# A gated graph network on one core: half of step 2 moved into the slots' ticks, and step 4 beside the scatter

### What does this kernel compute?

```python
msg_base = relu(edge_attr @ W1.T + b1) @ W2.T + b2      # (50000, 64), once
h = x
for _ in range(4):
    msg = msg_base * h[j]
    agg = segment_sum(msg, i, num_segments=100000)
    h = gru_cell(agg, h)          # r, z = sigmoid, n = tanh, h = (1-z)*n + z*h
out = layernorm(x + h)            # over the 64 features
```

### What was edited?

Stage A keeps step 1 of all 98 tiles but step 2 of every second tile only: 147 units. The other half of step 2 becomes 98 dense units of 512 nodes at the head of the ticks' list, so 490 dense units run instead of 392, the last 74 of them after the slots' last tick. The normalisation of the slots is no longer a loop behind the ticks: from tick 402 on, a pair of groups is taken every three ticks, with one Newton iteration of 16 columns for the pair. The scatter does not wait for all dense results: the sync engine counts the stored step 4 tiles in `c_done`, and before each pair GpSimd waits for the number that the pair's last target needs; the 25 numbers are read into its registers before the gathers of step 4. The sync engine stores x[target] (`store_xi`) one group a unit instead of two in five, 46 ahead of the loop instead of 35. x is loaded into three buffers and turned one unit earlier.

```diff
 def a_units():
-    units = [(1, 0)]
-    for j in range(1, A_TILES):
-        units += [(1, j), (2, j - 1)]
-    return units + [(2, A_TILES - 1)]
+    units = [(1, 0), (1, 1), (1, 2), (2, 0)]
+    for j in range(4, A_TILES + 2, 2):
+        units += [(1, i) for i in (j - 1, j) if i < A_TILES] + [(2, j - 2)]
+    return units
+
+def dense_units():
+    units = [(2, j) for j in range(B_TILES) if j // 2 % 2 == 1]
+    return units + [(3, j) for j in range(B_TILES)] + [(4, j) for j in range(B_TILES)]
...
-ROW_AT = 37
-ROW_STEP = 45
-XI_BEFORE = 35
+ROW_AT = 12
+ROW_STEP = 43
+XI_BEFORE = 46
 PAUSE = 8
+NORM_AT = 402
...
+        DENSE_TICKS = ND + 13
+        TICKS = max(len(TICK) + 4, DENSE_TICKS, NORM_AT + 3 * PAIRS + 1)
+
+        def center_at(tick):
+            p, r = divmod(tick - NORM_AT, 3)
+            g = 2 * p + r
+            return g if p >= 0 and r < 2 and g < GROUPS else None
+
+        def newton_at(tick):
+            p, r = divmod(tick - NORM_AT, 3)
+            return p if r == 2 and 0 <= p < PAIRS else None
...
@@ sync: stage A
+                if xi_at < GROUPS:
+                    store_xi(xi_at)
+                    xi_at += 1
...
-                if n % 5 in (0, 2) and xi_at < GROUPS:
-                    store_xi(xi_at)
-                    xi_at += 1
...
@@ sync: ticks
+                q, due = divmod(tick - 13 - NB, 4)
+                if 0 <= q < B_TILES // 4 and due == 0:
+                    if q >= 1:
+                        for m in range(4 * (q - 1), 4 * q):
+                            dense_stored(NB + m)
+                        sp.sem_inc(S["c_done"], 4)
+                    for m in range(4 * q, 4 * q + 4):
+                        store_dense(NB + m)
...
@@ gpsimd
+                        pool.wait_ge(S["need_set"], 1)
+                        stored_by = [pool.value_load(need[P - 1:P, pair_groups(p)[-1]:pair_groups(p)[-1] + 1], min_val=1, max_val=B_TILES)
+                                     for p in range(PAIRS)]
...
-            for b in range(NYB):
-                pool.wait_ge(d_stored[b], 16 * len(range(b, HALVES, NYB)))
             last_node = pool.to_reg(N - 1)
             for g in range(GROUPS):
+                if g % 2 == 0:
+                    pool.wait_ge(S["c_done"], stored_by[g // 2])
+                    pool.sem_inc(S["y_begun"], 1)
                 pool.wait_ge(S["l_y"], g + 1)
...
@@ vector: ticks
+            def newton_s(p):
+                groups = pair_groups(p)
+                for g in groups:
+                    dve.wait_ge(S["l_square"], g + 1)
+                    nc.vector.tensor_reduce(var_s[:, g % 2 * GT:g % 2 * GT + GT], v3(sq_n[g % 2], GT), AX_X, ALU.add).then_inc(S["l_var"], 1)
+                w = GT * len(groups)
+                for n in range(NEWTON_OPS):
+                    newton(n, S["l_newton"], p * NEWTON_OPS, S["l_var"], groups[-1] + 1, var_s[:, 0:w], newton_s_tiles, w)
...
+                if tick >= NORM_AT:
+                    norm_s(tick)
...
-            for g in range(GROUPS + 1):
-                if g < GROUPS:
-                    center(g)
-                if g >= 1:
-                    scale(g - 1)
```

More of the change, by code:

```diff
@@ L51 @@
 NEWTON_OPS = 4 + 3 * NEWTON
-HALVES = 2 * GROUPS * STEPS
 GALL = GROUPS * STEPS
+PAIRS = (GROUPS + 1) // 2
 EARLY = 12224
@@ L94, in gnn_program @@
     UI = {u: n for n, u in enumerate(UA)}
+    DU = dense_units()
+    DI = {u: m for m, u in enumerate(DU)}
+    ND = len(DU)
+    NB = ND - B_TILES
     with ExitStack() as ctx:
@@ L123, in gnn_program @@
         nt2 = sb("nt2", [P, 16])
+        newton_b_tiles = (vhalf, rstd, nt1, nt2)
+        var_s = sb("var_s", [P, 16])
+        newton_s_tiles = tuple(sb(f"newton_s{i}", [P, 16]) for i in range(4))
+        rstd_s = newton_s_tiles[1]
+        need = sb("need", [P, GROUPS], I32)
         msgb = sb("msgb", [P, TILES * HID])
@@ L203, in gnn_program @@
         h_c = [carve(GW) for b in range(2)]
+        xi_n = [carve(GW) for b in range(3)]
+        sum_n = [carve(GT) for b in range(2)]
+        sq_n = h_c
         carve, at = carver(dense, DENSE)
-        x_t = [carve(GW) for b in range(2)]
+        x_t = [carve(GW) for b in range(3)]
         xm_st = [carve(GT * XROW) for b in range(2)]
@@ L240, in gnn_program @@
         sq_b = [carve(BW) for b in range(2)]
[L241 to L244, removed]
         psum = ctx.enter_context(nc.psum_tensor("psum", [P, 8 * 4 * P], F32))
@@ L260, in gnn_program @@
             "ones_ready", "ones_used", "split_step", "counted", "s8_ready", "prefixed", "map_step", "map_set",
-            "x_loaded0", "x_loaded1", "x_turned", "x_turn_copied", "xm_ready", "xm_stored0", "xm_stored1",
+            "x_loaded0", "x_loaded1", "x_loaded2", "x_turned", "x_turn_copied", "xm_ready", "xm_stored0", "xm_stored1",
             "gr_ready", "gn_ready", "gz_ready", "r_ready", "z_ready", "pre_ready", "n_ready", "diff_ready", "gated", "h_ready",
@@ L271, in gnn_program @@
             "xi_loaded0", "xi_loaded1", "xi_loaded2", "l_resid", "l_sum", "l_center", "l_square", "l_var", "l_newton", "l_y", "y_put",
+            "need_step", "need_set", "c_done", "y_begun",
         ):
@@ L320, in d_loads @@
         def d_loads(m):
-            return sum(1 if i < B_TILES else 2 for i in range(m % 4, m + 1, 4))
+            return sum(1 if i < NB else 2 for i in range(m % 4, m + 1, 4))
         TICK = []
@@ L333, in slot_at, with pair_groups @@
             return TICK[tick] if 0 <= tick < len(TICK) else None
+        DENSE_TICKS = ND + 13
[7 more added lines that the diff above has]
+            return p if r == 2 and 0 <= p < PAIRS else None
+        def pair_groups(p):
+            return range(2 * p, min(2 * p + 2, GROUPS))
         def half_of(a, b):
@@ L404, in load_x @@
                 rows, parts = tile_rows(x, j, A_TILES, 1024)
-                sp.dma_start(x_t[j % 2][0:parts, :], rows).then_inc(S[f"x_loaded{j % 2}"], 16)
-            load_x(0)
-            load_x(1)
+                sp.dma_start(x_t[j % 3][0:parts, :], rows).then_inc(S[f"x_loaded{j % 3}"], 16)
+            for j in range(3):
+                load_x(j)
             while xi_at < XI_BEFORE:
@@ L414, in _ @@
                     j = UA[n][1]
[L415 to L420, removed]
+                    if j + 3 < A_TILES:
+                        sp.wait_ge(S["x_turned"], j + 1)
+                        sp.wait_ge(S["xm_ready"], j + 1)
+                        load_x(j + 3)
+                if xi_at < GROUPS:
+                    store_xi(xi_at)
+                    xi_at += 1
+                if 1 <= n and n - 1 < NA and UA[n - 1][0] == 1:
+                    j = UA[n - 1][1]
                     sp.wait_ge(S["xm_ready"], j + 1)
@@ L470, in store_state, with dense_stored @@
                 sp.dma_start(slot_rows(slot_table[t + 1], g), h_c[G % 2]).then_inc(S[f"hc_stored{G % 2}"], 16)
+            def dense_stored(m):
+                sp.wait_ge(d_stored[m % NYB], 16 * uses(m, NYB))
             def load_dense(m):
-                j = m % B_TILES
+                step, j = DU[m]
                 if m >= 4:
                     sp.wait_ge(S["b_turned"], m - 3)
[L476 to L484, removed]
+                if (step - 1, j) in DI:
+                    dense_stored(DI[step - 1, j])
+                if m - 4 >= NB:
+                    sp.wait_ge(S["b_gn"], m - 3)
+                rows, parts = tile_rows(table[step - 1], j, B_TILES, 512)
+                sp.dma_start(d_in[m % 4][0:parts, :], rows).then_inc(S[f"d_loaded{m % 4}"], 16)
+                if step == STEPS:
                     rows, parts = tile_rows(x, j, B_TILES, 512)
@@ L488, in store_dense, with load_xi @@
             def store_dense(m):
-                j = m % B_TILES
-                if m < B_TILES:
+                step, j = DU[m]
+                if step < STEPS:
                     sp.wait_ge(S["b_rows"], m + 1)
-                    rows, parts = tile_rows(table[3], j, B_TILES, 512)
+                    rows, parts = tile_rows(table[step], j, B_TILES, 512)
                 else:
-                    sp.wait_ge(S["b_scaled"], m - B_TILES + 1)
+                    sp.wait_ge(S["b_scaled"], m - NB + 1)
                     rows, parts = tile_rows(out, j, B_TILES, 512)
                 sp.dma_start(rows, y_b[m % NYB][0:parts, :]).then_inc(d_stored[m % NYB], 16)
+            def load_xi(g):
+                if g >= 3:
+                    sp.wait_ge(S["l_resid"], g - 2)
+                sp.dma_start(xi_n[g % 3], slot_rows(slot_x, g)).then_inc(S[f"xi_loaded{g % 3}"], 16)
             load_state(0)
@@ L501, in _ @@
                 load_dense(m)
-            for tick in range(len(TICK) + 4):
+            for tick in range(TICKS):
                 k = slot_at(tick - 3)
@@ L509, in _ @@
                     load_mask(k // 2 + 1)
-                if tick + 3 < HALVES:
+                if tick + 3 < ND:
                     load_dense(tick + 3)
-                if 4 <= tick < B_TILES + 4:
```

(165 more changed lines are left out.)

### What did one profiled run look like?

How to read it: one execution, slowest core, us unless ns; L and a number is a source line. 1 busy time by engine, 2 the same in 40 slices (tenths; PEclk the granted TensorE clock), 3 DMA queues, 4 the chain that set the end, 5 groups by cost and what they waited for, 6 DMA issues and landing times.

```text
span 4121.5 us, 57411 instructions
## 1 busy us (share of the span) xinstructions
PE 3088.5 (75%) x14759; PEld 2095.5 (51%) x14759; DVE 3328.8 (81%) x8434; ACT 2188.7 (53%) x4853; POOL 2794.8 (68%) x2757
## 2 busy tenths in 40 slices
PE   5679699999997888888888889999989998400000
PEld 3432244444445666666666777777777776300000
DVE  7899767777777888878888889999989999899500
ACT  1210178888875666666666666666666665311000
POOL 7777706777707777757777577666377666577777
PEclk8689899999998999999999999999999999855555
DMA  7963867777745666656655556566554444322100
GB/s 98 123 76 50 85 166 205 217 214 213 219 150 132 151 145 148 143 129 150 146 145 142 141 150 153 146 155 153 141 139 127 130 127 113 78 63 62 37 20 18
DMA packets 693005, 535.89 MB, mean 130 GB/s; under 512 B 432080, under 2 KB 563419, under 8 KB 692685
## 3 DMA queue, kind: packets, MB, share of 16 engines
q1 hardware_dynamic: 604877, 431.59, 42.0%
q0 software_dynamic: 87808, 100.64, 13.2%
HBM read 315.80 MB, written 218.81 MB: 130 GB/s over the span
## 4 chain that ended last, share of the span: by engine, by line
DVE 19%; POOL 16%; PE 11%; issue 10%; ACT 2%; DMA 0%; DVEq 0%; ACTq 0%; POOLq 0%
POOL early L551 11%; POOL out_dram L610 5%; PE psum L753 2%; PE psum L770 2%; DVE early L1283 1%; DVE dense L1339 1%; DVE nt L1374 1%; PE psum L777 1%; DVE dense L1351 1%; PE psum L789 1%; PE psum L790 1%; DVE early L1320 1%; DVE nt L1372 1%; PE psum L739 1%; ACT early L909 1%
## 5 line engine op out<-in xcount | busy, mean ns | idle before, releaser
L551 POOL DMA_INDIRECT early<-table,src_row x1176 | 1212.2, 1031 | 574.5 <-issue 367.6
L753 PE MATMUL psum<-gate_w,early 128*128 128x256 f32 x3136 | 755.0, 384 | 0.8 <-DVE early L1295 0.8
L753 PEld LDWEIGHTS psum<-gate_w,early 128*128 128x128 f32 x3136 | 576.1, 194 | 66.1 <-DVE early L1295 1.3
L551 POOL DMA_INDIRECT early<-xm,src_node x392 | 413.1, 1054 | 222.6 <-issue 119.2
L704 PE MATMUL psum<-dense,gate_pair 128*128 128x512 f32 x1176 | 544.3, 599 | 5.3 <-DVE dense L1247 3.1
L551 POOL DMA_INDIRECT early<-edge_rows,edge_idx x392 | 374.0, 954 | 250.8 <-issue 232.5
L1295 DVE TENSOR_TENSOR_SCAN early<-early,psum 64x512 f32<-64x512 f32 x392 | 496.0, 1265 | 25.4 <-PE psum L739 24.3
L610 POOL DMA_INDIRECT out_dram<-msgb,rep_idx x392 | 399.6, 1019 | 152.8 <-issue 126.7
L551 POOL DMA_INDIRECT msgb<-x_dram,early x392 | 391.3, 998 | 119.3 <-issue 119.0
L770 PE MATMUL psum<-dense,gate_pair 128*128 128x256 f32 x1568 | 424.3, 393 | 60.3 <-ACT dense L915 60.1
L770 PEld LDWEIGHTS psum<-dense,gate_pair 128*128 128x128 f32 x1568 | 281.6, 190 | 157.6 <-ACT dense L915 127.4
(11 more groups left out here) (183 smaller groups left out, 6694.0 us busy)
## 6 DMA issues: line engine op xcount, KB each, us to landing
early<-run_mask SPq DMA_DIRECT2D x196, 256.0 KB
dense<-table SPq DMA_DIRECT2D x390, 128.0 KB
table<-dense SPq DMA_DIRECT2D x194, 256.0 KB, 2.3
table<-early SPq DMA_DIRECT2D x147, 256.0 KB
early<-table SPq DMA_DIRECT2D x147, 256.0 KB
xm<-dense SPq DMA_DIRECT2D x98, 260.0 KB, 4.1
table<-dense SPq DMA_DIRECT2D x195, 128.0 KB
dense<-x_dram SPq DMA_DIRECT2D x195, 128.0 KB
```

The costliest lines, as they stand in the source:

```text
L551: pool.indirect_dma_start(out=o, out_offset=None, in_=rows, in_offset=bass.IndirectOffsetOnAxis(ap=idx, axis=0)).then_inc(s, 16)
L753: mm = nc.tensor.matmul(slot_gates[k % 2][:, u, :], X[k % 2][:, u * P:(u + 1) * P], gate_w[:, :], start=False, stop=(u == 3), skip_group_c ...
```

### What were the times without the change?

| | before |
|---|---|
| median of 3 runs | 4115.44 us (4113.56 to 4116.35) |
| profiled execution, its own time / span | 4123.57 us / 4121.5 us |
| busy: PE / VectorE (DVE) / ScalarE (ACT) / GpSimd (POOL) | 75% / 81% / 53% / 68% |
| 392 gathers of sorted edge rows (L551): busy + idle before them | 374.0 + 250.8 us |
| 392 scatters (L610): busy + idle before them | 399.6 + 152.8 us |

### What was expected?

The prediction took three successive stretches to set the end: stage A paced by PE, the slots' ticks, and the tail with the scatter. It summed 4115 - 160 - 45 + 49 to about 3955 us, between 3890 and 4015.

### Did it help?

The edit saved 4.4% of the run time.

| | before | after |
|---|---|---|
| median | 4115.9 us (4 runs, 4113.56 to 4123.6) | 3936.12 us (4 runs, 3929.82 to 3944.74) |
| ratio to before, 95% interval | | 0.9564 (0.9547 to 0.9582) |
| span of the profiled execution | 4121.5 us | 3942.9 us |

The account below looks back on a forecast made before the run.

Parts of the forecast that it names:

- Stage A: First stretch, 1,024-node units at a pace set by PE: 147 units instead of 196, 160 us saved.
- The 147 units: Stage A's remaining units: 4.0 us each (an estimate) instead of 3.87, 588 us together.
- The earlier x[target] stores: Sync queue, stage A: storing x[target] earlier was to cost 10 us.
- The slots' ticks: Second stretch, ticks that carry slots: about 40 us saved in the text, 45 in the sum.
- the ticks at about -3 us: 416 slot ticks: some 30 us saved by exchanging units, less 20 for normalisation and 10 for reading counts.
- the earlier start of the scatter: End of the slots' ticks: the scatter starts about seven ticks earlier, -42 us.
- The tail: Third stretch, scatter with 74 step 4 units and normalisation beside it: 575 us instead of 526, 49 lost.
- the base: Tail before the change: the scatter ran alone for 526 us.
- The tick of 6.3 us: Tail tick without slots but with three more us of normalisation: about 6.3 us, 62 of them.
- the tick without normalisation: Tail tick without slots or normalisation: 3.8 us, 25 of them.
- the last scatters: End of the tail: they wait for the counts and end some 25 us after ticks taking about 550 us.
- The strongest way to be slower: Dense-only tail: PE's granted clock falls to half, 87 ticks at about 8 us, end near 4170 us; slower overall 0.03.

### Why was the prediction right?

The prediction said 3955 us, between 3890 and 4015; measured were 3936. It added up three stretches of the span; they missed by about +9, -17 and -15 us, so the sum is closer than some of the terms inside it, as told below.

**The main cause.** The change moved dense work from stage A, where it lay alone on the path, to beside the scatter, under which PE had been idle for its whole 526 us. Neither half gives that by itself. With the move alone (the scatter held back until every dense result was stored) the kernel took 4388.55 us in one run, 1.068 times the kernel before it, because GpSimd stood idle for 511.6 us until the moved work was done and only then scattered. With the overlap alone (all of step 2 back in stage A) it took 4093.6 us, 0.9963 of before, because nothing was left to run beside the scatter. With both it took 3936.12 us, 0.9564 of before.

**Stage A: forecast -160 us, measured -150.6** (first scan at 1119.8 instead of 1270.4 us). Two errors nearly cancelled, and that was luck. The 147 units were put at 4.0 us each, for the extra turning and copying of x. From the end of the standstill to the last unit they take (1104.3 - 552.6)/145 = 3.8 us, with PE 92% busy; before, behind a shorter standstill, it was (1255.8 - 522.4)/193 = 3.8 us too, so the extra work cost nothing that shows. The earlier x[target] stores were put at 10 us; they cost nearly 40. Twenty-three stores issued one behind the other took 67 us (before, 13 took 36), and stage A's first `xm` store stood behind them, so that the gap between two units grew from 16.1 to 53.1 us. That standstill was the mis-sized term. It is still the better trade: with the stores spread as before, the units ended at 1062.0 instead of 1104.3 us, but the gathers of the sorted rows, 500 us in a row that start behind the last store, ended at 1123.8 instead of 1064.6, and the kernel took 3961.22 us (0.9645 of its before, against 0.9564).

**The slots' ticks: forecast about -45 us in the sum (its text says 40), measured -61.7** (first scan to first scatter). Here too two terms missed in opposite directions. The forecast had the ticks at about -3 us (-33 for 98 cheap units in place of 74 dear ones and 24 empty places, +20 for the normalisation, +10 for the 25 register loads) and the earlier start of the scatter at -42. From the first scan to the last the ticks took 2318.4 us instead of 2302.2, which is 16 longer. With all of step 2 back in stage A, so without the exchange of units, they took 2340.2: that puts the exchange at about -22, and normalisation and register loads (14.5 us in the trace) at about +38 together. The start of the scatter moved by 78 us, from 16 us behind the last scan to 62 us ahead of it. The forecast counted seven ticks of six us; these seven take nearly 9 us each, as its own sum for the tail had them, and the 16 us behind the last scan were left out.

**The tail: forecast +49 us (575 instead of 526), measured +33.7** (first scatter to end, 566.8 instead of 533.1 us). Seven of the 15 us lie in the base, which the forecast took to the start of the last scatter and not to the end. The other eight are what is left of two larger errors. The tick of 6.3 us was right: 16 dense units in 100 us, with VectorE 90% to 92% busy. So, nearly, was the tick without normalisation (forecast 3.8 us, ten units in 40 us). What was too large is their number: 25 such ticks were counted, but only some 12 units remained behind the last scaling, and the 13 ticks that drain the pipeline are not full ones; the last dense result was stored 518 us behind the first scatter (3893.7 us) and not about 550. Against that, the last scatters ended 49 us behind that store instead of 25, because 40 of them stood behind the second wait for a count.

GpSimd's own time shows what the dense work cost the tail. The two waits for the counts, which came at the end as forecast, are 19.7 us (11.0 and 8.7), and the scatter's DMAs were busy 13.7 us longer (413.3 instead of 399.6); together they make nearly all of the 33.7. The rest of its idle time is as before (128.1 us, against 126.7), so without the two waits the scatter paced itself, and the ticks beside it were all but hidden.

**The strongest way to be slower did not come.** The forecast feared that PE's clock would fall to half in the dense-only tail and its ticks grow to 8 us. The granted clock did fall, to 0.79 and 0.81 over stretches in which PE was 63% to 66% busy, from 0.95 to 1.00 in the stretches with slots ahead of them; that is a mixture of its two levels, 1.2 and 2.4 GHz, and the same four gate matmuls took 1.13 us in one tick and 2.07 in another. But the ticks stayed at 6.25 us. VectorE was busy for all but 8% to 10% of them, so the lower clock can have cost them some 0.6 us each at most; how much it did cost was not tried. Once the normalisation was done a tick took 4 us, and the granted clock was 1.00 between 3840 and 3880 us, with PE 73% busy.

### What carries over to other kernels?

When a long single-engine phase ends a kernel, look for work that can be delayed into it, and change both ends at once: starting the phase earlier is worth little without work beside it, and delaying work made this kernel 279 us slower (4388.55 us in one run, against 4109.09) while a wait for all of it stood ahead of the phase. Replace that wait with a count per piece, and check that the delayed work ends at about the time the phase does; here the two ended within 50 us of each other. When a stage gets shorter, look at the chain beside it that had slack before: here 500 us of gathers had waited unseen, and the stores in front of them had to move as well.

### What did the runs show of the hardware?

The stores of x[target] write 256 bytes to a row of a 516-byte pitch. Twenty-three of them, 256 KB each, took 67.2 us to issue, 2.9 us each or about 90 GB/s. All transfers together moved 116 GB/s in that time, while stage A with its mixture of transfers moved 237 to 244 GB/s between 660 and 1060 us. The DMA engines' busy tenths and the GB/s between 440 and 580 us, in 40 slices of 3.5 us, and the stores' median time to landing there:

```profile
DMA  5211015999999999999999999999996292768469
GB/s 95 32 29 28 21 28 110 120 178 224 113 106 120 116 106 87 104 116 135 91 111 126 110 96 96 90 95 83 128 143 110 22 224 71 200 194 299 124 181 375
...
edge_rows<-msgb SPq DMA_DIRECT2D x27, 256.0 KB, 12.4
```

The engines were 90% busy or more, and the `xm` store behind the burst in the sync engine's queue was issued only at 540.6 us. The Trainium skill, "DMA: Bandwidth & Descriptors", section "Specifications", asks for at least 512 bytes a transfer for line rate; this trace agrees in direction, and no run here tried longer rows.

Reading 25 counts into GpSimd's registers took from 2775.9 to 2790.4 us, one every 0.59 us:

```profile
L641 POOLq TENSOR_LOAD <-need x25: 295/297/509, 2775.9 to 2790.1; - x25
```

The same page of the Trainium skill, section "Latency and other measured facts", gives about 600 ns as the floor of such a load; the spacing here agrees with it, though the record of one load is only 0.295 us long.
